# Three attention stages on one core: two ScalarE operations change slots, the first joint is copied ahead of K's second block, and the fill has more matmuls on ones

### What is the reference?

```python
def _mha(xq, xkv, Wq, bq, Wk, bk, Wv, bv, Wo, bo, mask, h):
    q, k, v = heads(xq @ Wq + bq), heads(xkv @ Wk + bk), heads(xkv @ Wv + bv)
    scores = jnp.einsum('bhqd,bhkd->bhqk', q, k) / jnp.sqrt(jnp.float32(dk))
    prob = jax.nn.softmax(jnp.where(mask, scores, -1e9), axis=-1)
    out = jnp.einsum('bhqk,bhkd->bhqd', prob, v)
    return out.transpose(0, 2, 1, 3).reshape(b, lq, d) @ Wo + bo

x = tgt + _mha(tgt, tgt, ...)                       # stage 0
x = x + _mha(x, encoder_out, ...)                   # stage 1
x = x + (jax.nn.relu(x @ W1 + b1) @ W2 + b2)
out = _mha(x, ctx, ...) + x                         # stage 2, mask turned round
return (out - mu) * rsqrt(var + 1e-5) * gamma + beta
```

### Which lines change?

In the table, `act_turn_joint` of the second block goes from slot 9 to slot 8, and `act_take_sums` of the first block goes from slot 9 to slot 11, except in the last unit. In the fill, the matmuls on the ones behind the first unit's projections go from 34 to 70, and 14 are added behind the second unit's Q and K. For the first unit, the DMA queue copies the first block's joints behind the second block's Q and ahead of its K; it did so behind both.

```diff
--- before.py
+++ after.py
@@ -54,14 +54,14 @@
     "dve_centre": 11, "dve_norm_out": (14, 15), "pe_hidden": (9, 10, 10, 11), "act_relu": (9, 10, 10, 11),
     "pe_ffn_out": (12, 13, 14, 14), "dve_ffn_residual": (14, 15),
     "act_max_hi": (8, 0), "dve_max_lo": (9, 1), "pe_turn_max": (10, 3), "act_take_max": (10, 3),
-    "pe_weigh": (8, 0), "act_take_sums": (9, 1),
+    "pe_weigh": (8, 0), "act_take_sums": (11, 1),
     "pool_bias": 1, "pool_hand_over": 14, "pool_bias_t": 14, "pe_count": 3, "dve_some": 3,
     "pe_q": (4, 4), "dve_take_q": 4, "act_part_q": 5, "pool_lo_q": 6, "pe_k": (5, 5), "act_take_k": 6, "act_part_k": (7, 6, 6), "pool_lo_k": 8,
-    "pe_fill_v": (4, 5), "act_load_ffn": 14, "pe_last_residual": 9, "pe_last_sums": 12, "dve_last_normalise": 12, "pe_last_ctx": 13, "pe_last_weigh": 12,
-    "act_k_first": (13, 4), "act_turn_joint": (2, 9), "pe_v": ((12, 14), (12, 13), (12, 14)), "act_take_v": 1, "act_x_hi": 14, "pool_x_lo": 14,
+    "pe_fill_v": (4, 5), "act_load_ffn": 14, "act_last_sums": 9, "pe_last_residual": 9, "pe_last_sums": 12, "dve_last_normalise": 12, "pe_last_ctx": 13, "pe_last_weigh": 12,
+    "act_k_first": (13, 4), "act_turn_joint": (2, 8), "pe_v": ((12, 14), (12, 13), (12, 14)), "act_take_v": 1, "act_x_hi": 14, "pool_x_lo": 14,
 }
 FFN_STEP = 6
-WARM_FIRST, WARM_BETWEEN = 60, 34
+WARM_FIRST, WARM_BETWEEN, WARM_LAST = 60, 70, 14
 SCALE = HEAD ** -0.5
 BLOCKED = -2.0 ** 100
 ALL_BLOCKED = TOKENS * BLOCKED
@@ -379,12 +379,14 @@
                     sp.dma_start(raw[:, o], t[f"mask{e.stage}"][e.batch, o].rearrange("(t p) q -> p t q", p=P)
                                  ).then_inc(mask_ready[e.p], 16)
 
-            def copy_stacks(a, j):
+            def copy_stacks(a, j, which="qk"):
 
                 reached(sp, t_mm, a, HEADS, BLOCK_SLOTS * (j + 1), back=2)
                 apart(sp, sp_passed)
                 for parts, to, part, places, done in ((q_parts, q_stack, 0, (0, 1), q_hi), (q_parts, q_stack, 1, (2,), q_lo),
                                                           (k_parts, k_second, 0, (0, 2), k_hi), (k_parts, k_second, 1, (1,), k_lo)):
+                    if (parts is q_parts) != ("q" in which) and which != "qk":
+                        continue
                     reached(sp, done, a, 1, 1)
                     apart(sp, sp_passed)
                     for c in places:
@@ -452,11 +454,10 @@
                 if b.valid:
                     copy_max(b, 0)
                 if a.valid:
-                    if a.u_min > 0:
-                        copy_joints(a, 0)
-                    copy_stacks(a, 1)
                     if a.u_min == 0:
-                        copy_joints(a, 0)
+                        copy_stacks(a, 1, "q")
+                    copy_joints(a, 0)
+                    copy_stacks(a, 1, "k" if a.u_min == 0 else "qk")
                 if d.valid:
                     store(d)
 
@@ -749,6 +750,8 @@
                             for m in range(HALVES):
                                 project_v(a, m)
                             keep_running(WARM_BETWEEN)
+                        else:
+                            keep_running(WARM_LAST)
                     for m in range(HALVES):
                         if a.valid and a.u_min == 1 and k == AT["pe_fill_v"][m]:
                             project_v(a, m)
@@ -1247,7 +1250,7 @@
                         split_x(e)
                     if FFN_STEP <= b.u_min < FFN_STEP + 4 and k == AT["act_load_ffn"]:
                         load_ffn(b.u_min - FFN_STEP)
-                    if c.valid and k == AT["act_take_sums"][0]:
+                    if c.valid and k == (AT["act_last_sums"] if is_last(c) else AT["act_take_sums"][0]):
                         take_sums(c, 0)
                     if d.valid and d.stage == 1:
                         for m2 in range(4):
```

### Where does the old version spend its time?

How to read it: one execution, slowest core, us unless ns; L and a number is a source line. 1 busy time by engine, 2 the same in 40 slices (tenths; PEclk the granted TensorE clock), 3 DMA queues, 4 the chain that set the end, 5 groups by cost and what they waited for, 6 DMA issues and landing times.

```text
span 687.5 us, 16614 instructions
## 1 busy us (share of the span) xinstructions
PE 653.9 (95%) x5278; PEld 554.2 (81%) x5326; DVE 391.1 (57%) x1052; ACT 445.5 (65%) x956; POOL 248.1 (36%) x265
## 2 busy tenths in 40 slices
PE   7799999999999999999999999999999999999884
PEld 6687788878887888898888888889888778878663
DVE  4566666766675662626262626262625877787644
ACT  4357778677788774747475756565656777777652
POOL 4426526341545352222222423231313554563101
PEclk9669999999999999999999999999999999999998
DMA  4646645455777692424242525253534576554210
GB/s 135 193 108 191 202 135 169 137 170 138 214 198 189 163 235 72 140 72 139 70 139 70 148 87 147 83 135 95 141 86 135 139 202 170 182 137 125 88 50 31
DMA packets 94517, 93.80 MB, mean 136 GB/s; under 512 B 17441, under 2 KB 84385, under 8 KB 94449
## 3 DMA queue, kind: packets, MB, share of 16 engines
q1 hardware_dynamic: 90848, 87.21, 44.7%
q10 hardware_dynamic: 2736, 3.34, 1.7%
q0 software_dynamic: 864, 2.40, 1.2%
HBM read 28.69 MB, written 6.29 MB: 51 GB/s over the span
## 4 chain that ended last, share of the span: by engine, by line
PE 78%; issue 6%; ACT 6%; DVE 4%; DMA 2%; SPq 2%; ACTq 1%; POOL 0%; DVEq 0%; POOLq 0%
PE ps_o L612 12%; PE ps_t L593 12%; PE ps_s L547 12%; PE ps_d L678 8%; PE ps_d L667 8%; PE ps_a L493 7%; PE ps_o L493 5%; PE ps_d L641 4%; ACT stack L1099 2%; PE ps_d L648 2%; PE ps_d L631 2%; PE ps_t L588 2%; ACT sums L1142 1%; PE ps_d L624 1%; SPq L391 1%
## 5 line engine op out<-in xcount | busy, mean ns | idle before, releaser
L1135 ACT ACTIVATE probs<-ps_t 128x512 f32<-128x512 f32 x384 | 225.7, 597 | 172.4 <-PE ps_t L593 170.5
L849 DVE TENSOR_REDUCE mx<-ps_s 128x2 f32<-128x512 f32 x288 | 194.9, 690 | 175.9 <-PE ps_s L547 173.3
L547 PE MATMUL ps_s<-stack 96*128 96x256 f32 x576 | 132.8, 314 | 6.7 <-DVE mx L855 2.8
L593 PE MATMUL ps_t<-stack 100*128 100x256 f32 x576 | 117.5, 287 | 0.5 <-ACT probs L1135 0.5
L855 DVE CUSTOM_DVE_ANT_0 ps_s<-ps_s,bias 128x256 f32<-128x256 f32 x192 | 78.1, 448 | 53.5 <-PE ps_s L547 52.2
L547 PEld LDWEIGHTS ps_s<-stack 96*128 96x128 f32 x576 | 93.2, 196 | 14.8 <-DVE mx L855 6.9
L612 PE MATMUL ps_o<-probs,v_c 128*32 128x256 f32 x1520 | 92.0, 382 | 0.5 <-ACT kf L1058 0.5
L593 PEld LDWEIGHTS ps_t<-stack 100*128 100x128 f32 x576 | 90.0, 192 | 2.6 <-ACT probs L1135 1.7
L1305 POOL TENSOR_TENSOR q_parts<-qf,q_parts 128x512 fp32r<-128x512 f32 x23 | 29.3, 1272 | 144.7 <-ACT q_parts L1084 144.7
L1338 POOL COPY bias_c<-bias_a 128x512 bf16<-128x512 bf16 x24 | 14.6, 609 | 166.7 <-issue 103.4
L612 PEld LDWEIGHTS ps_o<-probs,v_c 128*32 128x32 f32 x1520 | 44.8, 110 | 31.1 <-issue 0.7
(11 more groups left out here) (140 smaller groups left out, 1025.1 us busy)
## 6 DMA issues: line engine op xcount, KB each, us to landing
stack<-q_parts SPq DMA_DIRECT2D x144, 128.0 KB, 2.9
stack<-k_parts SPq DMA_DIRECT2D x144, 128.0 KB, 2.4
stack<-stack SPq DMA_DIRECT2D x96, 192.0 KB, 3.4
x_wait<-res SPq DMA_DIRECT2D x16, 256.0 KB, 2.3
xq<-x_wait SPq DMA_DIRECT2D x16, 256.0 KB, 3.2
xkv<-in_ctx SPq DMA_DIRECT2D x16, 256.0 KB, 3.9
res<-x_wait SPq DMA_DIRECT2D x16, 256.0 KB, 2.8
raw<-in_mask SPq DMA_DIRECT2D x16, 256.0 KB, 4.9
```

The lines of the kernel that those rows point to most:

```text
L547: last = mm(ps_s[slot % 2][:, q * TOKENS:(q + 1) * TOKENS], q_stack[j][b.p][0:STACK_ROWS, slab, q * P:(q + 1) * P], k_stack[0:STACK_ROWS], ...
L593: last = mm(ps_t[slot % 2][:, k * TOKENS:(k + 1) * TOKENS], k_stack[0:MAX_ROWS, k * P:(k + 1) * P], q_stack[j][c.p][0:MAX_ROWS, slab, :], ...
L849: nc.vector.tensor_reduce(mx[b.p][:, :, place[0], place[1], place[2]], ps_s[slot % 2][:].rearrange("p (t q) -> p t q", t=HALVES), AXIS.X, ...
L1135: nc.scalar.activation(probs[:, probs_at(block_of(slot), slot % BLOCK_SLOTS)], ps_t[slot % 2][:], ACT.Exp, scale=SCALE).then_inc(exp_done, 1)
```

### How long did it take before?

| | |
|---|---|
| time, median of 3 runs | 690.85 us (688.51 to 692.27) |
| the profiled execution | 689.3 us, span 687.5 us |
| TensorE busy | 653.9 us, 95% |
| TensorE weight loads (beside its matmuls) | 554.2 us, 81% |
| ScalarE busy | 445.5 us, 65% |
| VectorE busy | 391.1 us, 57% |
| GpSimd busy | 248.1 us, 36% |
| granted TensorE clock, 0 to 69 us in four slices of 17 us | 0.9, 0.6, 0.6, 0.9 of full |

### What was predicted before the run?

TensorE, busy for 95% of the span, was taken to bound the kernel. Savings of 4.5 (maxima), 2 (first joint) and 1 us (clock) summed to 7.5 off 690.85, so 683.3 us; range 678 to 688.5.

### What happened to the run time?

Faster: a run takes 1.7% less time than it did.

| | before | changed |
|---|---|---|
| time, median (range) | 691.56 us (688.51 to 692.78) | 679.38 us (678.76 to 679.74) |
| profiled execution, its span | 689.3 us, 687.5 us | 678.76 us, 676.9 us |

The ratio is 0.983, 95% interval 0.980 to 0.986: 12.2 us less. That is inside the range given (678 to 688.5), close to its lower end; the likeliest case given, 683.3, was 7.5 us less than before. The profiled execution of before was one of the faster ones, so the two traces are only 10.6 us of span apart.

A forecast was written before the change was run, and what follows sets the result against it.

The forecast's parts named there:

- the likeliest case given: Whole kernel: 7.5 us off 690.85, so 683.3 us; faster was given a chance of 0.74.
- the largest term: Slot 12: half the value projection waits for ScalarE's copy of row maxima; 4.5 of 5.1 us taken as saved.
- The step that failed: Sizing slot 12's wait for the maxima: 5.1 us in 14 waits, of which 4.5 us counted as saved.
- The fill: Start of the kernel: 2 us from the earlier first joint and 1 us from TensorE's clock falling later, if at all.
- the first joint: In the fill: its copy, moved ahead of three copies of K, lands some 2 us sooner, saving 2 us.
- The matmuls on the ones: In the fill: 36 added ones occupy TensorE's idle time, so its clock falls later, if at all; 1 us.
- The term for ScalarE's queue: Turn one slot earlier, weighed values two later: maxima up to about 1.1 us sooner, 4.5 us saved.
- The strongest way to slower: Slot 8: joint's copy not landed, ScalarE stalls, 0.3 us in 24 steps, fill's gain lost; about 695 us; slower 0.07.

### Why was the prediction right in its cause and too small in its size?

**The main cause** is the copy of the row maxima on ScalarE. TensorE is busy for 95% of the time before the change and waits for little; but in fourteen steps of stages 0 and 2 half of the value projection needed a PSUM bank that this copy frees, and two other operations of ScalarE, the sign turn of a joint and a copy of weighed values, 0.5 to 0.6 us of its queue each, stood in front of it. With those two moved and nothing else, the kernel took 679.88 us against 691.04, 11.2 us less; the whole change took 679.38 against 691.56, 12.2 less. The prediction named this as the largest term, and that was right.

**The step that failed is the size of that term.** It was put at 4.5 us, from a row that showed 5.1 us in 14 waits. With the two operations of ScalarE moved and nothing else, these 14 steps gave back 8.7 us in the trace, and the last step 0.8 more. The row shows too little of what the late copy cost. It counts a wait from the modelled end of the matmuls before: what it shows as 0.40 us in stage 0 moved the projection by 0.56, and what it shows as 0.30 in four steps of stage 2 moved it by 0.47 (a row of the weight loads has these four again, as 0.51 each). And the six matmuls behind a wait took 0.95 us in place of 0.87. In one step of stage 2 the gain was 0.9 us: a matmul some 3 us further on sat idle for 0.26 us before and no longer does, probably because it needs the copy of those maxima in the stack, and the last step, which has no value projection, gained 0.76 us at such a matmul. The time between two fixed matmuls in one step, 2.18 us with the wait and 1.62 without, carries more of this than the wait that is shown.

**Either move alone brings most of it, which the prediction did not ask.** It had the maxima come forward by 1.1 us against a wait of 0.4. In the step looked at they came forward by 1.0 us, and TensorE could use only some 0.6 of it. With the sign turn moved alone the kernel gained 7.6 us, with the copy of weighed values alone 6.7, and with both 11.2; in a full step of stage 0 it was mostly 0.5, 0.5 and 0.6 us.

**The fill was put at 3 us, and by the medians it is worth 0.5 to 1.2, neither clear of the noise.** With the added matmuls and the earlier joint alone the kernel took 689.86 us against 691.04, with an interval that holds no change at all; and the whole change, at 679.38, is 0.5 us from ScalarE's two moves alone. Of the 3 us, 2 were for the first joint, copied ahead of K's second block, and they did come: its signs were turned at 25.04 us in place of 27.02. They were given back a few microseconds later. The second block's copies of K went behind it, so that block's joints were turned at 31.44 in place of 30.36; and ScalarE, which takes its work in order, had the first block's maxima queued behind that turn. TensorE waited 3.17 us for them (1.40 in a second trace, where its clock had fallen sooner), where before it showed no wait, and of the 2 us 0.58 were left (0.75). The copy that was moved ahead made the one behind it late, and the prediction followed only the first. In the traces of the changed kernel another 1.7 to 1.8 us came between 34 and 55 us, where TensorE's full clock was back some 4 us sooner than with the fill's part alone; whether the change or the run did that is open, and of it the medians show little.

**The matmuls on the ones did nothing for the time that can be measured.** The prediction counted 1 us for them. With 34 in place of 70, and none of the 14 added ones, the changed kernel took 679.47 us against 679.23. The prediction read the fall of the clock near 20 us as the effect of 2.71 us of idle time. Two other traces with 34 of them, and 2.65 and 2.72 us of idle time, have no such fall, and a third with 2.72 us has it and recovers within one projection. Nor did the fall cost anything at the first transposes of maxima: in the old order of the copies they came at 33.77 us with it and 33.81 without, and in the new order, counted from the start of the matmuls on the ones, 20.27 us with it and 20.32 and 20.26 without.

**That the sum came out inside the range is luck in part.** The term for ScalarE's queue was 5 us too small by the trace and nearly 7 by the medians, that for the fill some 2 us too large, and the measured time lies 1.4 us above the lower end.

**The strongest way to slower did happen, once in this trace.** It was that ScalarE would come to the turn in slot 8 before the joint's copy had landed, with the exponentials behind it. ScalarE waited for such copies for 20.5 us in 14 waits, where it had been 3.7 us in 2. Two of these are the fill's, where TensorE waited too. Of the twelve others one reached it: at the start of stage 2 ScalarE stood 3.02 us, an exponential came late behind it, and TensorE waited 1.25 us:

```profile
528.74 0.63 ACT L1102 ACTIVATE stack<-stack 96x512 fp32r<-96x512 f32 x1 [3.02 <-DMA stack<-stack]
529.28 0.57 ACT L1138 ACTIVATE probs<-ps_t 128x512 f32<-128x512 f32 x1
```

```profile
529.91 0.51 PE L594 MATMUL ps_t<-stack 100*128 100x256 f32 x2 [1.25 <-ACT probs L1138]
```

That step was 0.99 us longer than before, the only one of stage 2 that lost. The second trace of the same kernel has no such loss there: it gained 0.14 us in that step. With 34 matmuls on the ones two steps of stage 2 show it, with waits of 0.15 and 0.43 us. The price named for this case, 695 us, does not follow from its own figures: 0.3 us in each of 24 steps are 7.2 us, which make 698 on top of 690.85, or 693.6 with the 4.5 us for the maxima still saved.

### What carries over to other kernels?

Where one engine is nearly always busy, look for the waits that come back in each step, however short, and then at what stands in the other engine's queue just ahead of the operation that ends them; an operation that nobody waits for yet can be moved behind it, as the copy of weighed values was here, and one that is moved ahead has to have its data by then, as the sign turn at times had not. Size such a term by the interval between two fixed instructions, with the wait and without, rather than by the idle time in the row, and ask how much earlier the waiting engine could go on at all before adding up two moves. Where a DMA is put ahead of another on one queue, follow the one that became late as far as the one that became early.

### What did the runs show of the hardware that was not expected?

The time at which TensorE's full clock came back in the fill differed between traces of the same work: between 40 and 45 us the granted clock was 0.90 and 0.83 in two traces of the changed kernel and 0.50 in that of the fill alone, which is the same program up to there, with TensorE busy for 4.79, 5.00 and 5.00 of the 5 us. Between 34 and 55 us that put the two kinds of trace another 1.8 us apart. The Trainium skill, on the page "TensorE: Matmul & The Clock Gate", Part 1, says that the number of matmuls at the lower clock is run-variable for one and the same kernel at its start; the traces here show such a difference at a later place, between two kernels that are alike up to it.

After an idle time of 2.6 to 2.7 us in the same place, behind 34 matmuls on the ones, the clock fell within the next two projections in two traces (2.71 and 2.72 us idle) and not in three others (2.60, 2.65 and 2.72 us).

ScalarE's waits for the joints' copies grew from 3.7 to 20.5 us, and outside the fill only one of twelve showed up in a wait of TensorE.
